# Moving four residual products of chunk 6 one turn earlier, and splitting the last selection into parts of 256, 128 and 128 tokens

**Profile.** One profiled execution on the slowest core, in us unless ns is written; L12 is line 12 of the kernel. 1 busy time (PEld: TensorE's weight loads), 2 busy tenths in 40 slices (PEclk: granted clock), 3 DMA queues, 4 the chain that ended last, 5 costly groups with the idle time before them and its releaser, 6 DMA issues.

```text
span 416.7 us, 6684 instructions
## 1 busy us (share of the span) xinstructions
PE 404.6 (97%) x2532; PEld 356.6 (86%) x2535; DVE 324.2 (78%) x557; ACT 194.5 (47%) x400; POOL 152.5 (37%) x203
## 2 busy tenths in 40 slices
PE   6998999999999999999999999999999999989995
PEld 3787887889889898989988898898989898878895
DVE  2487479986879679696887869796797958777996
ACT  4536436451573508642383515835085424636542
POOL 2434722223361316505164224603264052625015
PEclk9999999999999999999999999999999999999999
DMA  3965030430008100270005400080003300010002
GB/s 103 325 242 127 2 102 1 114 115 2 0 2 217 61 0 2 50 230 1 2 0 133 146 2 0 2 227 2 2 1 75 102 2 1 2 50 0 2 0 102
DMA packets 19990, 26.53 MB, mean 64 GB/s; under 512 B 2163, under 2 KB 15478, under 8 KB 19958
## 3 DMA queue, kind: packets, MB, share of 16 engines
q1 hardware_dynamic: 19670, 25.64, 21.4%
q10 hardware_dynamic: 288, 0.46, 0.3%
HBM read 12.72 MB, written 4.20 MB: 41 GB/s over the span
## 4 chain that ended last, share of the span: by engine, by line
PE 89%; DVE 5%; ACT 2%; issue 1%; DMA 1%; POOL 1%; POOLq 0%; SPq 0%; DVEq 0%; ACTq 0%
PE ps_g L1066 8%; PE ps_g L1068 7%; PE ps_g L1067 7%; PE ps_u L1066 7%; PE ps_u L1068 7%; PE ps_u L1067 7%; PE ps_y L1199 6%; PE ps_y L1200 6%; PE ps_y L1201 6%; PE ps_a L1116 4%; PE ps_a L1134 3%; PE ps_a L1133 3%; PE ps_a L1068 2%; PE ps_a L1067 2%; PE ps_a L1066 2%; PE ps_a L1132 2%
## 5 line engine op out<-in xcount | busy, mean ns | idle before, releaser
L489 ACT ACTIVATE sil_all<-ps_g 128x512 f32<-128x512 f32 x64 | 37.9, 591 | 112.0 <-PE ps_g L1068 112.0
L785 DVE TENSOR_TENSOR h_all<-sil_all,ps_u 128x512 f32<-128x512 f32 x64 | 43.8, 684 | 31.1 <-PE ps_u L1068 24.4
L1199 PE MATMUL ps_y<-wd_h,hs_h 128*128 128x256 f32 x224 | 65.2, 291 | 0.5 <-DVE hs_l L685 0.5
L1200 PE MATMUL ps_y<-wd_l,hs_h 128*128 128x256 f32 x224 | 63.0, 281 | 0.0
L1201 PE MATMUL ps_y<-wd_h,hs_l 128*128 128x256 f32 x224 | 62.8, 280 | 0.0
L495 ACT ACTIVATE habs<-h_all 128x512 f32<-128x512 f32 x64 | 40.1, 626 | 32.4 <-DVE h_all L785 27.7
L1066 PE MATMUL ps_g<-x1T_h,wgu_h 128*128 128x512 f32 x128 | 51.7, 404 | 0.7 <-DVE x1T_l L685 0.7
L1066 PE MATMUL ps_u<-x1T_h,wgu_h 128*128 128x512 f32 x128 | 51.4, 402 | 0.0
L1068 PE MATMUL ps_g<-x1T_h,wgu_l 128*128 128x512 f32 x128 | 50.6, 395 | 0.0
L1068 PE MATMUL ps_u<-x1T_h,wgu_l 128*128 128x512 f32 x128 | 50.5, 395 | 0.0
L1067 PE MATMUL ps_g<-x1T_l,wgu_h 128*128 128x512 f32 x128 | 50.5, 394 | 0.0
(11 more groups left out here) (212 smaller groups left out, 1028.7 us busy)
## 6 DMA issues: line engine op xcount, KB each, us to landing
xT_in<-in_x_t SPq DMA_DIRECT2D x16, 256.0 KB, 4.4
xin<-in_x SPq DMA_DIRECT2D x8, 512.0 KB, 5.2
qdup<-qk SPq DMA_DIRECT2D x14, 256.0 KB, 3.5
kst<-k SPq DMA_DIRECT2D x28, 128.0 KB, 2.7
out_y<-x SPq DMA_DIRECT2D x7, 512.0 KB, 3.5
h_all<-in_w_gu SPq DMA_DIRECT2D x4, 512.0 KB, 8.1
kst<-qk SPq DMA_DIRECT2D x14, 128.0 KB, 3.8
x<-in_w_down SPq DMA_DIRECT2D x1, 512.0 KB, 10.1
```

Of the source, the lines that this page charges most:

```text
L489: act.activation(sil[m % 2], ps_g[m % 2][:], ACT.Silu).then_inc(sil_ready, 1)
L785: dve.tensor_tensor(h[g][:, m], sil[m % 2], ps_u[m % 2][:], ALU.mult).then_inc(h_ready, 1)
L1199: pe.matmul(dst, hs_h[g][:, m, cols], wd_h[:, g, j], start=opens, stop=False, skip_group_check=True)
L1200: pe.matmul(dst, hs_h[g][:, m, cols], wd_l[:, g, j], start=False, stop=False, skip_group_check=True)
```

**Starting point.**

| | before |
|---|---|
| median of 3 runs | 418.72 us (418.68 to 418.84) |
| profiled execution: time, span | 418.64 us, 416.7 us |
| TensorE busy, matmuls | 404.6 us (97%) |
| VectorE busy | 324.2 us (78%) |
| ScalarE busy | 194.5 us (47%) |
| GpSimd busy | 152.5 us (37%) |
| chain that ended last, by engine | PE 89%, DVE 5%, ACT 2% |
| granted TensorE clock in 40 slices | 9 in each |

**Computes.**

```
x = layernorm(x + blended @ Wo * out_scale)                  # x1 in the kernel
h = silu(x @ w_gate) * (x @ w_up)
g = h.reshape(B, S, I // 4, 4)
_, idx = top_k(abs(g), 2)                                    # keep the 2 largest of 4
h_sparse = (g * mask(idx)).reshape(B, S, I)
x = layernorm(x + h_sparse @ w_down)
```

**Modification.** The four products that add x1 of chunk 6 leave `last_turn_end` and go into turn 6, between its last down products but one and the transposes of chunk 7's x1. The last group's selection, its high copies, its low differences and its down products run in three parts, of tiles 0 and 1, of tile 2 and of tile 3, in place of two parts of two tiles.

```diff
+END_PARTS = ((0, 1), (2,), (3,))
+        def end_columns(part):
+            return slice(END_PARTS[part][0] * P, (END_PARTS[part][-1] + 1) * P)
...
             def end_high(c, part, k):
-                m, cols = slice(2 * k, 2 * k + 2), slice(part * T, (part + 1) * T)
+                m, cols = slice(2 * k, 2 * k + 2), end_columns(part)
                 act.wait_ge(hs_ready, c * 4 + (2 + 2 * part + k + 1))
...
                 squares2(p)
                 for k in range(2):
                     end_high(c, 1, k)
+                for k in range(2):
+                    end_high(c, 2, k)
                 norm2(p, ACT_TILES, 0)
...
             def end_group(c, part):
 
-                cols = slice(part * T, (part + 1) * T)
+                cols = end_columns(part)
...
             def end_low(c, part, k):
-                m, cols = slice(2 * k, 2 * k + 2), slice(part * T, (part + 1) * T)
+                m, cols = slice(2 * k, 2 * k + 2), end_columns(part)
...
-                for part in range(2):
+                for part in range(len(END_PARTS)):
                     end_group(c, part)
                     for k in range(2):
                         end_low(c, part, k)
...
                 down(c, 0, 2)
+                if n == CHUNKS - 1:
+                    add_x1(c, False)
                 for k in range(KT):
                     x1T(n, k, turn_more)
                 down(c, 0, 3)
...
                 for m in range(GRP):
                     gate_up(c, 1, m)
-                add_x1(c - 1, False)
                 for m in range(GRP):
                     down(c - 1, 1, m)
                 pe.wait_ge(sil_ready, c * 8 + 8)
                 add_x1(c, True)
                 for m in range(GRP):
                     down(c, 0, m, False, True)
-                for part in range(2):
-                    for t in (2 * part, 2 * part + 1):
+                for part, tiles in enumerate(END_PARTS):
+                    for t in tiles:
                         for m in range(GRP):
                             if m % 2 == 0:
                                 pe.wait_ge(hs_lo, c * 4 + (2 + 2 * part + m // 2 + 1))
                             down(c, 1, m, False, True, (t,))
```

**Estimate beforehand.** The prediction took TensorE to bound the last turn, VectorE 0.30 us behind, with VectorE and GpSimd setting the end afterwards. Its terms, +0.1 (turn 6) +1.6 (VectorE's extra part) -0.4 (wait gone) = +1.3 us, gave 420.0 us, range 419.3 to 420.5.

**Outcome.** Change in run time: +0.47%.

| | before | after |
|---|---|---|
| median | 418.75 us (418.68 to 419.06, 6 runs) | 420.73 us (420.58 to 421.0, 6 runs) |
| ratio, 95% interval | | 1.0047 (1.0034 to 1.006) |
| profiled execution: time, span | 418.64 us, 416.7 us | 420.84 us, 418.7 us |

The change makes the kernel slower by 1.98 us (1.4 to 2.5 by the interval). In the code after, lines stand 4 to 8 lower: the selection is L888 to L903 (L882 to L897 before), `hs_l` is L691 (L685), the moments L913 and L915 (L907, L909), the final normalisation L920 (L914), GpSimd's normalisation of chunk 6 L390 (L386), its roots L434 and L436 (L430, L432), `add_x1` L1281 (L1273).

A forecast was written before the change was run, and what follows sets the result against it.

The forecast's parts named there:

- TensorE's 1.7 us fall off the path: Last turn: TensorE loses 1.7 us of x1 products, but VectorE and GpSimd then set the end, so that gain does not count.
- turn 6 grows by about 0.1 us: Turn 6: the x1 products, 1.7 us, fall into TensorE's 1.38 us wait for GpSimd's x1, adding about 0.1 us.
- the wait of 0.40 us for TensorE vanishes: Last LayerNorm: tile 3's moments come 2.92 us after the first, not 3.32, no longer waiting for TensorE: -0.4 us.
- The estimate of 4.05 us for a part of 128 tokens: Last selection on VectorE: thirteen operations on 128 tokens take 4.05 us, as 0.08 us of each operation does not shrink.
- 8.1 us for the two parts, and so VectorE 1.6 us later: Last selection: two 128-token parts take 8.1 us against 6.5 for one of 256, so VectorE reaches the LayerNorm 1.6 us later.

The follow-up runs named there:

- the split alone: Kernel before, with only the last selection split into parts of 256, 128 and 128 tokens, x1 products left in the last turn: 420.85 us, ratio 1.005.
- the move alone: Kernel before, with only the four x1 products moved into turn 6, last selection left in two parts of 256 tokens: 418.35 us, ratio 0.999.

**Why the prediction was right in its main mechanism and wrong in size.**

**Main cause of the outcome.** The kernel became 1.98 us slower because the last selection sits in VectorE's chain, and splitting 256 tokens into twice 128 made that chain 2.04 us longer: 8.56 us of VectorE for 6.52. VectorE had been only 0.4 us behind TensorE, so now it sets the end, whether or not TensorE is freed of the x1 products. Of the 2.04 us, 1.6 are costs per instruction and per dependency that do not shrink with the tile, and 0.44 us are a collision with GpSimd. With the split alone the kernel took 420.85 us, with both changes 420.73, before 418.75 to 418.76.

**The step that TensorE's 1.7 us fall off the path was right.** VectorE had waited only 0.30 us for TensorE before the last tile's moments. With the move alone the kernel took 418.35 us, a gain of 0.4 us (0.27 by its trace), where work that bounds the end would have given back some 1.55, and TensorE then waited 0.78 us for VectorE. With both changes TensorE waits 1.68 us. What TensorE's busy share of 97% hid is that the second engine was less than half a microsecond behind.

**The step that turn 6 grows by about 0.1 us was right.** It grew by 0.12 to 0.14 us: the products take 1.7 us and stood in for a wait of 1.38 us and the issue time around it.

**The step that the wait of 0.40 us for TensorE vanishes was right.** The last tile's moments started 2.93 us after the first, against 3.32 us before, -0.39 us.

**The estimate of 4.05 us for a part of 128 tokens was right for an undisturbed part.** Seven such parts measured between 4.03 and 4.09 us. In the kernel after, float32 operations of 256 elements start 0.34 us apart (402.69 to 403.03) and those of 128 elements 0.21 us (403.82 to 404.03), so some 0.08 us does not halve. Thirteen times that is about 1.0 us of the 1.6; the rest is put down to the waits between dependent steps and for ScalarE's copy, which come once per part. With all 512 tokens in four parts, the first 256 also took 8.09 us for 6.52. By the Trainium skill, page "VectorE: DVE Perf Modes", section "The TRN2 errata — SBUF-src ops pay a fixed extra latency per instruction", a float32 tensor_tensor addition of N elements takes (N + 151)/0.96 ns, which is measured there at 512 and 2048 elements; worked out from it as an estimate, 512, 256 and 128 elements take 0.69, 0.42 and 0.29 us. The traces agree: 0.68 to 0.69, 0.42 to 0.43 and 0.28 to 0.29 us.

**The step that failed: 8.1 us for the two parts, and so VectorE 1.6 us later.** It took every operation at its undisturbed duration. The prediction had put nothing of GpSimd beside the last part. That part took 4.47 us, because two of its operations ran beside GpSimd's normalisation of chunk 6 (407.77 to 409.02 us): 0.48 us for 0.28, and 0.47 for 0.22. The term was 2.04 us and not 1.6. With that normalisation moved to ScalarE the part took 4.03 us, the operations 0.28 and 0.23, and the kernel 420.27 us, 0.46 us less and inside the range forecast. GpSimd's work stood at the same place before, but there it met VectorE's longer differences and was the one to lose: 2.04 us for what took 1.25 after, and 1.08 us where VectorE had nothing to do. That VectorE's work caused this lengthening is argued from these rows; no run took it away. By the Trainium skill, page "SBUF — State Buffer", section "Who interferes with whom", a VectorE instruction with two inputs in SBUF and a GpSimd instruction that reads SBUF exclude each other, and the second to issue waits for the first. The traces before and after agree in that one engine or the other is longer when the two meet, though a 128-element operation that started at 407.90 us, inside the recorded span of GpSimd's work, took its usual 0.29 us.

**The sum by what was measured:** +0.13 (turn 6) + 2.04 (two parts for one) - 0.39 (wait gone) = +1.78 us. That is what the traces have: from the last product ahead of the changed code to the last normalisation it took 48.91 us before and 50.69 after. It is +1.98 us by the times. The other 0.2 us are not in this work: the part of a run's time outside the profiled span was 1.81 to 1.91 us in fifteen executions before and 2.14 to 2.20 in six after, 0.3 us more, while the median span grew by 1.65 us (416.9 to 418.55). The prediction added its sum to the time before and so took this part as unchanged. Why it grew is open. So the range, which ended at 420.5 us, was missed by 0.2 us, for the collision's 0.44 us and for these 0.3; without either the time would have lain inside it, which is shown for the collision and only reckoned for the other.

**What to carry to other kernels.**

Ask of the engine that stands second how far behind it is before moving work off the first: here 1.7 us taken from TensorE were worth 0.4 us. Read a gain of this size between the same two events in both traces as well as from the times: one execution stood 0.57 us late before any changed instruction, and the time outside the span moved by 0.3 us. Splitting a chain of many short dependent operations for an earlier start pays only where the receiving engine would otherwise wait; here thirteen operations and one crossing to ScalarE cost 1.6 us at each halving of 256 tokens. And when pieces shift, lay the other engines' timelines beside the piece that now ends last: work off the path, such as a normalisation that nobody awaits, can hold it up and may fit into another engine's idle time.

**What the runs showed of the hardware.**

VectorE and GpSimd slow each other where GpSimd normalises from SBUF beside VectorE operations with two inputs in SBUF, and which of the two loses differs with what meets. GpSimd's pair of 256-element normalisations took 1.08 us with VectorE idle and 2.04 us beside VectorE operations of 512 elements, where VectorE took its usual 6.52 us for the part. Beside operations of 128 elements the pair took 1.25 us and VectorE lost 0.44 us. With ScalarE doing the normalisation (four tiles in 2.08 us) VectorE lost nothing: 4.03 us for the part.
